# Two layers with a state-space scan on one core: buffers for B*du and for squares, the engine of four layernorm sums and of y's first term

### What is the reference?

```python
xn = _layernorm(x)
x = x + attn0(xn) + ffn0(xn)     # attn0: gated 512-1248-512 network and a Taylor sum of 6 terms
xn = _layernorm(x)               # ffn0: dense, and 8 low-rank experts weighted by sparsemax
x = x + attn1(xn) + ffn1(xn)     # ffn1: dense with a low-rank addition

# attn1
x, gate = split(hidden @ W_in.T)
x = silu(causal_conv4(x) + conv_b)
ts, Bm, Cm = map(rms, split(x @ W_x.T, (32, 16, 16)))
dt = softplus(ts @ W_dt.T + b_dt)
for t in tokens:                 # state: 1024 x 16
    state = state * exp(dt[t] * A) + (dt[t] * x[t]) * Bm[t]
    y[t] = (state * Cm[t]).sum(n)
return ((y + x * D) * silu(gate)) @ W_out.T
```

### What was edited?

There are three `bu` buffers in place of two. One buffer `sq` takes the squares of both layers, in place of `sq0` and `sq1`, so a layer's squares wait for the variance of the layernorm that came before in a fixed order; the rms of B and C takes its squares from `sm1`. For blocks 3 and 4 TensorE sums the four tiles itself, by four matmuls that accumulate, in place of VectorE's sum and one matmul. The term n = 0 of y is written by ScalarE (`cy`). The transposes of y and the steps that finish z (`yt`, `fin`) go by 128 tokens and four channel tiles, where they went by two channel tiles and the whole block. The four lists of steps are new in all but their names; the steps `yo`, `ya` and `yl` exist but are not used, since TENSOR_Y is empty.

```diff
+TENSOR_Y = ()
+TENSOR_SUMS = 3
...
-NBU, NHS = 2, 4
+NBU, NHS = 3, 4
...
 TENSOR_ORDER = (
...
-    ab:0+/0 mean0+/1 var0+ router+/0 updelta+/1 lora+/0 experts+ gu:0+/2 gu:1+/3 base+ loraout+ mean0++/0
-    down:0+ down:1+ tay:0+ gu:2+/1 gu:3+/2 gu:4+/1 gu:5+/2 down:2+ gu:6+/1 gu:7+/2 gu:8+/3 down:3+ down:4+
-    tay:1+ gu:9+/1 down:5+ down:6+ tay:2+ tay:3+ var0++ down:7+ down:8+ ab:1+/1 gu:0++/0 down:9+ router++/1
-    updelta++/2 base++ down:0++ lora++/0 experts++ tay:0++ tay:1++ loraout++ mean1+/0 gu:1++/1 var1+ tay:2++
-    winx:0+/0 down:1++ winx:1+/0 winx:2+/1 winx:3+/2 gu:2++/0 gu:3++/1 gu:4++/0 gu:5++/1 down:2++ down:3++
-    gu:6++/0 down:4++ down:5++ wx+/0 down:6++ gu:7++/1 gu:8++/2 down:7++ gu:9++/1 down:8++ rms+ tay:3++ down:9++
-    ct+/0 dx:0+/1 dx:1+/2 g:0+/0
...
+    ab:0+/0 mean0+/1 var0+ router+/0 updelta+/1 lora+/0 experts+ gu:0+/2 gu:1+/3 gu:2+/0 mean0++/1 gu:3+/2
+    gu:4+/0 gu:5+/3 base+ tay:0+ tay:1+ down:0+ down:1+ tay:2+ gu:6+/0 tay:3+ down:2+ down:3+ gu:7+/2 gu:8+/0
+    gu:9+/3 down:4+ down:5+ loraout+ ab:1+/2 ab:2+/0 var0++ ab:3+/2 down:6+ down:7+ ab:4+/0 router++/1 down:8+
+    down:9+ updelta++/0 base++ lora++/0 experts++ mean1+/1 gu:0++/2 var1+ loraout++
+    """,
+    """
+    mean0++/0 winx:0/1 down:0+ winx:1/1 winx:2/2 winx:3/3 g:0/1 gu:1+/2 gu:2+/1 gu:3+/2 gu:4+/1 wx/2 gu:5+/3 rms
+    down:1+ ct/2 down:2+ dx:0/1 dx:1/2 tay:0+ gu:6+/3 gu:7+/1 gu:8+/2 down:3+ down:4+ tay:1+ gu:9+/1 down:5+
...
+def by_scalar(i, c):
+    return by_tensor(i, c) or i // (SIZES[c] // P) % NS == 0
...
+LN_ORDER = [(0, 0)] + [x for c_ in range(NB) for x in ((0, c_ + 1), (1, c_)) if x[1] < NB]
...
                 elif s == "var0":
-                    pe.wait_ge(s_sqsum[0], 2 * c + 2)
-                    mm(psum("mean0", 0, c)[:, TB:TB + tb], mean_w, sm0[:, 0:tb], True, True).then_inc(s_var[0], 1)
+                    if c >= TENSOR_SUMS:
+                        pe.wait_ge(s_sq[0], c + 1)
+                        for k in range(KH):
+                            m = mm(psum("mean0", 0, c)[:, TB:TB + tb], mean_w, sq[:, k, 0:tb], k == 0, k == KH - 1)
+                    else:
+                        pe.wait_ge(s_sqsum[0], 2 * c + 2)
+                        m = mm(psum("mean0", 0, c)[:, TB:TB + tb], mean_w, sm0[:, 0:tb], True, True)
+                    m.then_inc(s_var[0], 1)
...
                     dve.wait_ge(s_tp, p + 1)
-                    if n == 0:
-                        dve.wait_ge(s_ct, c + 1)
-                        after(dve, s_yt, NP * (c - 1) + 2 * jg + 2)
-                        V.tensor_scalar(y, psum("tp", i, c)[:, :], ct[:, c % 2, tc, 0:1], None, ALU.mult).then_inc(s_stt, 1)
+                    if by_scalar(i - tcs, c):
+                        dve.wait_ge(s_cy, N_CY[i - tcs, c])
+                        if n > 1:
+                            dve.wait_ge(s_stt, N_ST[i, c] - 1)
...
                     act.wait_ge(s_xc[l], c + 1)
-                    A((sq0, sq1)[l][:, :, 0:tb], (xn0, xn1[:, c % 2])[l][:, :, 0:tb], ACT.Square).then_inc(s_sq[l], 1)
+                    at = LN_ORDER.index((l, c))
+                    if at:
+                        act.wait_ge(s_var[LN_ORDER[at - 1][0]], LN_ORDER[at - 1][1] + 1)
+                    A(sq[:, :, 0:tb], (xn0, xn1[:, c % 2])[l][:, :, 0:tb], ACT.Square).then_inc(s_sq[l], 1)
...
+                elif s == "cy":
+                    tc = i % tcs
+                    jg, n, K = unit(i // tcs, c)
+                    act.wait_ge(s_tp, PIECES[c] + i + 1)
+                    act.wait_ge(s_ct, c + 1)
...
+                        if c:
+                            act.wait_ge(s_yt, N_YT[SIZES[c - 1] // P * (jg + 1) - 1, c - 1])
+                        y = yacc[:, tc, jg * JG * P:(jg + 1) * JG * P]
+                    A(y, psum("tp", i, c)[:, :], ACT.Copy, scale=ct[:, c % 2, tc, n:n + 1]).then_inc(s_cy, 1)
```

More of the change, by code:

```diff
@@ new lines @@
+    mean1+/1 base++ tp:13/0 tp:14/2 var1+ updelta++/3 tp:15/0 winx:0+/1 down:0++ yt:0/0 tp:16/2 winx:1+/1
+    winx:2+/2 tp:17/0 tp:18/3 winx:3+/1 tp:19/0 tp:20/3 tay:0++ tp:21/0 tp:22/3 down:1++ tay:1++ tp:23/0 tp:24/3
+    tay:2++ tp:25/0 gu:2++/2 lora++/0 experts++ gu:3++/1 tp:26/2 tp:27/3 tay:3++ tp:28/1 gu:4++/2 down:2++
+    tp:29/1 gu:5++/2 tp:30/0 tp:31/1 wx+/3 yt:1/0 gu:6++/1 rms+ down:3++ down:4++ ct+/0 dx:0+/1 dx:1+/0 down:5++
+    down:6++ gu:7++/1 loraout++ gu:8++/1 gu:9++/0 g:0+/1
@@ new lines @@
+    lora++/1 experts++ gu:4++/2 tp:34/0 tp:35/3 tay:0++ tp:36/0 tp:37/2 tp:38/3 down:2++ tp:39/0 wx+/1 tp:40/0
+    tp:41/2 gu:5++/3 tp:42/0 tp:43/2 rms+ down:3++ tp:44/0 tp:45/2 ct+/1 dx:0+/3 gu:6++/1 tp:46/0 tp:47/2
+    down:4++ gu:7++/0 tp:48/1 tp:49/2 tp:50/3 down:5++ tp:51/0
+    """,
+    """
+    mean0++/1 dx:1/2 loraout+ tp:52-/0 tp:53-/3 down:6+ down:7+ tp:54-/0 tp:55-/2 gu:8+/3 tp:56-/0 tp:57-/2
+    tay:1+ tp:58-/0 tp:59-/2 gu:9+/3 down:8+ tp:60-/0 tp:61-/2 tp:62-/3 tay:2+ down:9+ tp:63-/0 yt:2-/2 var0++
@@ new lines @@
+    tp:38/1 tp:39/2 down:0++ gu:3++/0 gu:4++/1 tp:40/0 tp:41/2 wx+/3 down:1++ tp:42/0 down:2++ tp:43/2 rms+
+    tp:44/1 tay:0++ down:3++ tp:45/0 down:4++ ct+/1 tp:46/2 dx:0+/3 dx:1+/0 tp:47/1 tp:48/2 tay:1++ tp:49/1
+    tay:2++ tp:50/2 tp:51/1 gu:5++/3 tay:3++ loraout++ tp:52/1 tp:53/2 gu:6++/3 tp:54/1 tp:55/2 gu:7++/3
+    gu:8++/0 gu:9++/1 tp:56/2 tp:57/3 down:5++ down:6++ tp:58/2 tp:59/3 g:0+/0 down:7++ tp:60/1 tp:61/0 down:8++
+    g:1+/0
+    """,
+    """
+    tp:62-/1 tp:63-/2 down:9+ dx:2/0 dx:3/1 yt:2-/3 yt:3-/2 tp:0/3 tp:1/2 tp:2/3 tp:3/2 tp:4/3 tp:5/2 ffn1-
@@ new lines @@
+    tp:52/2 tp:53/3 dx:2+/1 tp:54/2 tp:55/3 tp:56/2 tp:57/3 tp:58/2 tp:59/3 tp:60/2 tp:61/3 dx:3+/1 tp:62/2
+    tp:63/3 g:3+/1
+    """,
+    """
+    yt:2-/2 yt:3-/3 tp:0/2 tp:1/3 tp:2/2 ffn1- tp:3/0 tp:4/1 tp:5/2 tp:6/3 wout:0- tp:7/0 tp:8/1 wout:1- tp:9/0
+    tp:10/2 tp:11/3 wout:2- tp:12/0 tp:13/1 wout:3- tp:14/0 tp:15/2 ffn1 yt:0/0 tp:16/1 tp:17/2 tp:18/3 tp:19/0
+    tp:20/1 wout:0 tp:21/2 wout:1 tp:22/0 tp:23/3 tp:24/1 tp:25/2 tp:26/0 tp:27/3 tp:28/1 tp:29/2 tp:30/0
+    tp:31/3 yt:1/0 wout:2 wout:3
@@ new lines @@
+    sc:0 sc:1 sc:2 gu:6+ gu:7+ sc:3 mean0++ gu:8+ sqsum0++ g:1 gu:9+ var0++ dt_c:2 sc:4 st:1 sc:5 st:2 sc:6 st:3
+    dt_c:3 st:4 st:5 sc:7 g:2 st:6 sc:8 sc:9 st:7 sc:10 st:8 sc:11 gu:0++ st:9 g:3 st:10 sc:12 x1+ st:11 xsum1+
+    gu:1++ sc:13 router++ mean1+ st:12 sc:14 sqsum1+ sc:15 st:13 sc:16 var1+ sc:17 st:14 sc:18 sc:19 st:15
+    power++ sc:20 fin:0 st:17 st:18 sc:21 sc:22 st:19 st:20 st:21 sc:23 sc:24 st:22 sc:25 sc:26 st:23 st:24
+    st:25 gu:2++ sc:27 sc:28 gu:3++ st:26 st:27 st:28 sc:29 gu:4++ experts++ sc:30 st:29 sc:31 gu:5++ st:30
@@ new lines @@
+    st:31 fin:1 rms+ gu:6++ dt_c:0+ gu:7++ dt_c:1+ gu:8++ gu:9++ g:0+
+    """,
+    """
+    sc:0 mean0++ sc:1 sc:2 sc:3 sc:4 sc:5 var0++ g:1 sc:6 x1+ sc:7 xsum1+ st:2 st:3 dt_c:2 sc:8 st:4 st:5 st:6
+    sc:9 mean1+ st:7 sc:10 st:8 sqsum1+ st:9 dt_c:3 out- sc:11 var1+ sc:12 g:2 st:10 st:11 sc:13 sc:14 st:12
+    sc:15 sc:16 st:13 st:14 st:15 sc:17 sc:18 sc:19 sc:20 st:16 st:17 st:18 st:19 sc:21 sc:22 st:20 st:21 sc:23
+    sc:24 st:22 st:23 sc:25 sc:26 gu:0++ st:24 st:25 sc:27 gu:1++ st:26 st:27 sc:28 router++ g:3 sc:29 sc:30
@@ new lines @@
+    gu:2++ st:28 st:29 sc:31 sc:32 sc:33 st:30 st:31 power++ fin:0 fin:1 gu:3++ sc:34 sc:35 sc:36 sc:37 gu:4++
+    st:34 st:35 sc:38 sc:39 st:36 st:37 experts++ st:38 sc:40 st:39 sc:41 sc:42 sc:43 st:40 st:41 sc:44 sc:45
+    st:42 st:43 gu:5++ rms+ sc:46 st:44 st:45 sc:47 sc:48 gu:6++ st:46 st:47 dt_c:0+ sc:49 sc:50 sc:51 gu:7++
+    st:48 st:49 st:50 sc:52 st:51 sc:53 sc:54 st:52 st:53 sc:55 dt_c:1+ sc:56 st:54 st:55 sc:57 sc:58 sc:59
+    st:56 st:57 sc:60 gu:8++ sc:61 st:58 st:59 sc:62 sc:63
@@ new lines @@
+    power++ sc:37 sc:38 gu:0++ st:36 st:37 experts++ sc:39 gu:1++ sc:40 gu:2++ st:38 st:39 sc:41 gu:3++ sc:42
+    sc:43 st:40 st:41 sc:44 sc:45 sc:46 gu:4++ st:42 st:43 st:44 rms+ sc:47 sc:48 st:45 sc:49 st:46 sc:50 st:47
+    st:48 sc:51 dt_c:0+ st:49 sc:52 st:50 st:51 sc:53 gu:5++ sc:54 st:52 st:53 sc:55 gu:6++ dt_c:1+ st:54 st:55
+    sc:56 gu:7++ sc:57 sc:58 st:56 st:57 sc:59 gu:8++ gu:9++ st:58 st:59 sc:60 sc:61 g:0+ sc:62 st:60 st:61
+    sc:63
+    """,
+    """
+    sc:0 sc:1 sc:2 g:1 st:62- x1+ st:63- sc:3 fin:2- fin:3- sc:4 sc:5 st:2 st:3 sc:6 dt_c:2 st:4 st:5 sc:7 sc:8
@@ new lines @@
+    sc:49 sc:50 dt_c:0+ st:48 st:49 sc:51 sc:52 sc:53 st:50 st:51 sc:54 dt_c:1+ st:52 st:53 sc:55 sc:56 st:54
+    st:55 sc:57 sc:58 st:56 st:57 sc:59 sc:60 sc:61 st:58 st:59 dt_c:2+ sc:62 st:60 sc:63 st:61 mz+ dt_c:3+
+    st:62 st:63
+    """,
+    """
+    sc:0 sc:1 fin:2- fin:3- sc:2 sc:3 g:2 g:3 st:1 sc:4 st:2 sc:5 sc:6 st:3 sc:7 st:4 sc:8 st:5 sc:9 st:6 sc:10
+    st:7 sc:11 st:8 sc:12 st:9 sc:13 st:10 sc:14 st:11 sc:15 st:12 sc:16 out- st:13 sc:17 st:14 sc:18 st:15
+    sc:19 fin:0 sc:20 st:17 sc:21 st:18 sc:22 st:19 sc:23 st:20 sc:24 st:21 sc:25 st:22 sc:26 st:23 sc:27 st:24
@@ L184 @@
+    sc:28 st:25 sc:29 st:26 sc:30 st:27 sc:31 st:28 st:29 st:30 st:31 fin:1 out
     """,
```

(166 more changed lines are left out.)

254 lines of the change are left out of this document (83 added, 171 removed).

### Where does the old version spend its time?

One profiled execution on the slowest core, in us unless ns is written; L12 is line 12 of the kernel. 1 busy time (PEld: TensorE's weight loads), 2 busy tenths in 40 slices (PEclk: granted clock), 3 DMA queues, 4 the chain that ended last, 5 costly groups with the idle time before them and its releaser, 6 DMA issues. The chain is left out here.

```text
span 823.9 us, 14514 instructions
## 1 busy us (share of the span) xinstructions
PE 731.1 (89%) x4310; PEld 647.9 (79%) x4310; DVE 635.7 (77%) x889; ACT 546.3 (66%) x1486; POOL 563.7 (68%) x542
## 2 busy tenths in 40 slices
PE   2999999999899999999999899989588967758975
PEld 1998898788788889889888789988377856647874
DVE  3235251457687899977989988888999999998994
ACT  1232172378978767996786477987787689677760
POOL 0010021268976868899879776999899979998981
PEclk9999999989999999999999999999789998879996
DMA  9775454443214643344534315443514211223200
GB/s 229 257 263 191 153 179 179 142 167 141 89 65 154 206 141 117 126 155 141 180 103 129 116 53 186 159 153 117 182 51 142 77 53 52 78 77 129 95 35 14
DMA packets 47271, 108.64 MB, mean 132 GB/s; under 512 B 5377, under 2 KB 15945, under 8 KB 47193
## 3 DMA queue, kind: packets, MB, share of 16 engines
q1 hardware_dynamic: 36297, 95.28, 34.0%
q10 hardware_dynamic: 10896, 12.42, 5.2%
HBM read 105.53 MB, written 2.16 MB: 131 GB/s over the span
## 5 line engine op out<-in xcount | busy, mean ns | idle before, releaser
L1241 POOL TENSOR_TENSOR bu<-du,Bb 128x1024 f32<-128x1024 f32 (+1 forms) x160 | 308.3, 1929 | 50.5 <-DVE hs L950 47.7
L950 DVE TENSOR_TENSOR_SCAN hs<-dA,bu 128x512 f32<-128x512 f32 x256 | 303.4, 1212 | 32.8 <-ACT dA L1149 8.4
L1149 ACT ACTIVATE dA<-dt,negA 128x255 f32<-128x255 f32 (+1 forms) x640 | 243.4, 421 | 99.2 <-DVE hs L950 97.6
L593 PE MATMUL fr<-xn,ring 128*128 128x256 f32 (+1 forms) x1240 | 232.7, 345 | 15.1 <-DMA ring<-chunks 5.9
L593 PEld LDWEIGHTS fr<-xn,ring 128*128 128x128 f32 x1240 | 201.2, 196 | 36.6 <-DVE yacc L965 6.1
L596 PE MATMUL fr<-cst,hs 128*128 128x128 f32 x1024 | 154.1, 294 | 41.3 <-DVE yacc L965 24.0
L965 DVE SCALAR_TENSOR_TENSOR yacc<-fr,ct,yacc 128x512 f32<-128x512 f32 x240 | 170.0, 738 | 12.5 <-PE fr L596 11.5
L596 PEld LDWEIGHTS fr<-cst,hs 128*128 128x128 f32 x1024 | 126.5, 151 | 64.1 <-DVE yacc L965 33.4
L1177 POOL TENSOR_TENSOR h<-h,sig 128x256 f32<-128x256 f32 (+1 forms) x50 | 30.9, 620 | 128.6 <-ACT sig L998 119.8
L593 PE MATMUL acc<-h,down_sb 128*128 128x256 f32 (+1 forms) x400 | 76.5, 338 | 1.6 <-POOL h L1177 0.9
L593 PEld LDWEIGHTS acc<-h,down_sb 128*128 128x128 f32 x400 | 63.8, 191 | 7.8 <-POOL h L1177 1.1
(11 more groups left out here) (113 smaller groups left out, 875.8 us busy)
## 6 DMA issues: line engine op xcount, KB each, us to landing
ring<-chunks SPq DMA_DIRECT2D x110, 512.0 KB, 4.1
down_sb<-down_w SPq DMA_DIRECT2D x50, 256.0 KB, 3.5
gate_sb<-gate_w SPq DMA_DIRECT2D x40, 256.0 KB, 3.0
ring<-res SPq DMA_DIRECT2D x15, 512.0 KB, 3.5
Bb<-bcast ACTq DMA_DIRECT2D x12, 512.0 KB, 5.0
ring<-res SPq DMA_DIRECT2D x15, 256.0 KB, 3.5
Bb<-bcast ACTq DMA_DIRECT2D x8, 256.0 KB, 3.9
xx<-x_t ACTq DMA_DIRECT2D x3, 512.0 KB, 10.2
```

The source lines that it names most:

```text
L593: return nc.tensor.matmul(out, w, x, start=start, stop=stop, skip_group_check=True)
L950: V.tensor_tensor_scan(hs[:, K % NHS, cols], dA[p % 2][:, :], bu[:, K % NBU, cols], 0.0, ALU.mult, ALU.add).then_inc(s_scan, 1)
L1149: m = A(dA[p % 2][:, d * tb + 1:(d + 1) * tb], dt[:, j, 1:tb], ACT.Exp, scale=negA[:, j, n:n + 1])
L1241: TT(b, du[:, jg * JG:(jg + 1) * JG, 0:tb], Bb[:, n:n + 1, 0:tb].to_broadcast([P, JG, tb]), ALU.mult).then_inc(s_bu, 1)
```

### What were the times without the change?

| | us |
|---|---|
| median of 3 runs (lowest to highest) | 825.75 (824.9 to 828.18) |
| the profiled execution: its time, its span | 825.72, 823.9 |
| busy: TensorE, VectorE | 731.1, 635.7 |
| busy: GpSimd, ScalarE | 563.7, 546.3 |
| 256 scans on VectorE, 1212 ns each | 303.4 |
| 240 later terms of y on VectorE, 738 ns each | 170.0 |
| 160 products B*du on GpSimd, mean 1929 ns | 308.3 |
| GpSimd idle ahead of B*du, until a scan was done | 47.7 |

### What was predicted before the run?

TensorE and VectorE were taken to bound the kernel in turn, VectorE in the later half. From 825.75 us, less 18 (VectorE's work), 9 (earlier scan) and 2 (third buffer), plus 3 (TensorE), came about 800 us, between 784 and 818.

### Faster or slower?

The edit saved 1.7% of the run time.

The changed kernel takes 812.22 us (median of 4 runs, 811.88 to 813.4); the kernel before took 826.74 us beside it. The ratio is 0.9827 with a 95% interval of 0.9806 to 0.9848: 14.5 us less. The profiled execution took 813.4 us, its span is 811.6.

The account below looks back on a forecast made before the run.

Parts of the forecast that it names:

- the VectorE term: 16 first terms of y and the sums of blocks 3 and 4 leave VectorE: 23 us, 18 counted as paid.
- the TensorE term: 24 more matmuls less 8 on TensorE add some 6 us, of which 3 are charged.
- The size of the work: Work leaving VectorE: 11.4 us of y's first terms and about 11.9 us of sums in blocks 3 and 4, 23 us.
- the work is paid in the later half, and little before: VectorE has 116.8 of 120 us busy from 620 to 740 us, so work leaving it pays nearly in full there.
- The 9 us for the earlier start: 88 fewer matmuls of block 1 ahead of block 0's dt, about 30 us, start the scan sooner; 9 us counted.
- The third buffer: Saves at most the 6.8 us in which scans waited for B*du; 2 us counted.
- The stall that was feared on ScalarE: Copies wait for transposes ahead of the scan's exponentials; 16 stalls of 2 us would eat the 23 us. Strongest way to slower.

### Why was the prediction right in direction and too large in size?

The main cause of the 14.5 us is that the four lists of steps were drawn up anew for a kernel with three B*du buffers and a lighter VectorE. Together they carry blocks 1 and 2 through the scan in 157.5 and 155.5 us where it took 165.8 and 162.8. Neither half does it alone. With the lighter VectorE, the third buffer and the shared squares, but the old lists, the kernel took 829.6 us, 0.4% more than before. With the new lists and three buffers but VectorE's sums and first terms put back it took 828.2 us, as long as before within the measurement. With both it takes 812.2.

How they do it can be read in block 1, though no run moved TensorE's steps alone. In the old lists TensorE is busy there for 164.96 of 165.75 us, which leaves a lighter VectorE little to shorten. The new lists put some of that work elsewhere (64 matmuls of layer 0's Taylor sum become 24) and leave TensorE 155.70 us, which lets the block end in 157.50. With VectorE's work put back it takes 161.0 us and TensorE idles for 7 of them. So the lists free TensorE there, and the lighter VectorE is needed to keep up with it.

The prediction summed 18 us for VectorE's work, 9 for the earlier start of the scan and 2 for the third buffer, less 3 for TensorE's added matmuls: 26 us less, 800 us, between 784 and 818. That 812.2 lies in that range owes something to luck, since the terms were added up as if each paid by itself: the VectorE term and the TensorE term alone made the old kernel 5.4 us slower.

- **The size of the work was about right.** 23 us were read off VectorE's groups; these groups lost 23.5. Its busy time fell by 25.5 in all, and by 19 to 20.5 where that work alone was taken off or put back.
- **That the work is paid in the later half, and little before, was wrong.** It rested on 116.8 busy of 120 us. In the old lists block 3 had 3.9 us less VectorE work and took 1.25 us longer. In the new lists putting the work back cost 16.0 us, close to the 18 that were forecast, but by the profiles 9.5 us fell in blocks 1 and 2 and only 3.75 in block 3. Taking another 11.9 us off in blocks 1 and 2 returned 1 to 2, within the noise; whether block 3, where VectorE is busy for 125.9 of 132.5 us, would return more is open. A busy share tells how full an engine is, not what it waits for next: here every engine goes through a fixed list, and when one step is gone the engine can arrive sooner at a wait for a step that stands late in a neighbour's list. In the old lists with the lighter VectorE it waited 9.5 us longer for exponentials and 5.0 longer for transposes. The Trainium skill says on "Perfetto Trace Analysis", section "Identifying the Most-Contended Engine", that the engine with the highest occupancy is to be optimized first, and it does not take TensorE's busy share for its headroom. Here 11.9 us less on TensorE (90% busy over the span) and 11.9 us less on VectorE (75%), each taken out of the changed kernel, returned nothing that stands out of the noise. Over the whole span that does not bear the rule out; by stretches the rule is not refuted, since only 2.7 us of the TensorE work lay in block 1, where that engine is full.
- **The 9 us for the earlier start were wrong.** The scan does start 31 us sooner, as forecast, but block 1's first scan came at 289.25 us where it came at 286.0, and in all of the kernels that were run between 283.25 and 293.25. The prediction named the reason itself, that the work is only moved behind on a TensorE with 7 us of slack, and counted 9 us all the same. The moved work fills TensorE in block 0: it is busy for 145.5 of 147.5 us, where it was for 107.9 of 113.25. The new lists, three buffers, shared squares and smaller steps for y measured together gained nothing without VectorE's relief (ratio 1.0015, 0.9995 to 1.0035), against the 11 us that were counted. If the lists are counted first and VectorE's work after them, this is the step that makes most of the difference between 26 and 14.5.
- **The third buffer was counted as a wait saved; it is a place in a list.** In the old lists it is worth some 2.8 us together with the shared squares (832.4 to 829.6), about the 2 that were forecast. In the new lists two buffers cost 39 us: 27 because GpSimd must make its products later in its list (839.3 us with three buffers and that list), 12 for the buffer itself (851.7). The waits for products in the trace of before could not show this, since they are those of a list that was made for two. Nor were 6.8 us the most that it could save: scans waited another 4.3 us for the small step behind a product.
- **The 3 us for TensorE stay open.** In the old lists the added sums made it 6.6 us busier, as was read, and block 1, where it was full, got 2.7 of them and took 3.25 us longer. In the new lists their price was not measured: with 13.0 us of other matmuls left out the changed kernel took 813.0 us.
- **The stall that was feared on ScalarE did not come in the new lists:** its 16 first terms waited 4.0 us for transposes in all. In the old lists it may have come in part, as the longer waits for exponentials.

That engines take their steps strictly in turn is seen in one wait in the old lists with the lighter VectorE: VectorE's scan stood idle for 3.52 us until an exponential was done, while ScalarE worked from 190.2 to 195.5 us on a convolution and a sigmoid that its list puts first. The Trainium skill has this on "PSUM — Partial Sum Buffer", section "Engine vs sequencer instructions": the queues of ScalarE, VectorE and GpSimd are strict first in, first out. The trace agrees.

What stays open is which chain of steps sets the 155.5 us of block 2, where no engine is full (TensorE 146.4, GpSimd 138.9, VectorE 137.8 us), and whether TensorE alone sets block 1. Work was not taken out of GpSimd or ScalarE. GpSimd's list is the only one that was shifted by itself, and the others may be as sensitive. The smaller steps for y's transposes and for z were in every kernel with the new lists, and what they are worth was not measured. The lists of the mixed kernels (old lists with the new parts, new lists with the old) were adapted by moving steps to where they stood in time, not tuned anew; an old order tuned for the new parts might do better than 829.6 us.

### What carries over to other kernels?

Where engines run fixed, interleaved lists of steps, work taken off a busy engine can be worth nothing until the lists are drawn up again for it, as it was here; change both together and do not add up the gains. Look in each stretch for the engine that never idles (here TensorE in block 1, 164.96 of 165.75 us) before easing another. Ask of a buffer how much earlier in its producer's list it lets the work stand, and not only how long the consumer waited in the old list. Before counting an earlier start, look at when the next stage can begin: here 31 us of head start ended at block 1's unchanged start.

### What did the runs show that was not expected?

Taking work off VectorE made the old kernel slower: 19 us less gave a ratio of 1.0069 (1.0048 to 1.0089), with 6.6 us more on TensorE, which was full in block 1. Leaving out 13 us of TensorE's matmuls gave 1.0061 (1.0037 to 1.0085): the clock granted to TensorE was lower in every run (0.936 to 0.945 of full, a mean of 1.2 and 2.4 GHz, against 0.951 to 0.958), and its busy time fell by 5.9 us only. Moving 53 of GpSimd's 160 products one to five places down its list, with not one instruction changed, cost 27 us (812.2 to 839.3), more than any of the parts brought.
